# Turning to tokens by groups in four 64x64 tiles of TensorE

## The diff under test

Groups 1 to 3 of the first turn and groups 0 to 2 of the second are turned as a whole, image by image, in four 64x64 tiles (rows of an image by columns of a 64-token quarter). Each of the group's two banks then holds one image of all its four pairs. The others are turned as they were. Trace, gate and the scale of W1 are made in 64x64 tiles, one per image, with the weights laid out for it, and the block matrix of ones falls away. The order lists of four engines are laid anew.

```diff
+BY_IMAGE = (1, 2, 3), (0, 1, 2)
...
-        def tok_groups(ap):
-            return ap.rearrange("t p h (b c) -> t (p h b) c", c=C)
+        def tok_groups(n, j):
+            g, b = j // 2, j % 2
+            if g in BY_IMAGE[n]:
+                return tm[:, gsl(g), :, b * C:(b + 1) * C].rearrange("t p h c -> t (p h) c")
+            return tm[:, hsl(j), :, :].rearrange("t p h (b c) -> t (p h b) c", c=C)
...
+            def turn_group(n, g):
+                if n == 0:
+                    pe.wait_ge(s_x[2 * g], 16)
+                    pe.wait_ge(s_x[2 * g + 1], 16)
+                else:
+                    pe.wait_ge(s_x1, 2 * g + 2)
+                for p in range(GP):
+                    for h in range(2):
+                        at = (p * 2 + h) * C
+                        for quarter in range(2):
+                            tokens = h * HALF + quarter * C
+                            for b in range(2):
+                                rows, to = slice(b * C, (b + 1) * C), slice(quarter * C, (quarter + 1) * C)
+                                mm = nc.tensor.matmul(bank(2 * g + b)[to, at:at + C],
+                                                      xs[rows, g * GP + p, tokens:tokens + C],
+                                                      const("centre")[rows, rows], start=True, stop=True)
+                                if (p, h, quarter) == (GP - 1, 1, 1):
+                                    mm.then_inc(s_turn[n], 1)
...
+            def by_image(to, weights, moving):
+                for b in range(2):
+                    rows = slice(b * C, (b + 1) * C)
+                    mm = nc.tensor.matmul(to[rows, :], weights[rows, 0:C], moving[rows, :], start=True, stop=True)
+                return mm
...
-                nc.tensor.matmul(bank(2 * g)[:, AT_TRACE:AT_TRACE + GP], blk_ones[:, :], diag[:, gsl(g)],
-                                 start=True, stop=True).then_inc(s_tr, 1)
+                by_image(bank(2 * g)[:, AT_TRACE:AT_TRACE + GP], ones_f, diag[:, gsl(g)]).then_inc(s_tr, 1)
...
-                pe.wait_ge(s_norm[1], j + 1)
+                pe.wait_ge(s_norm[1], 2 * (j // 2) + 2 if j // 2 in BY_IMAGE[1] else j + 1)
...
-                    (turn, 0, 0), (turn, 0, 1), (turn, 0, 2), (turn, 0, 3), (turn, 0, 4), (turn, 0, 5), (turn, 0, 6),
-                    (token_mean, 0), (turn, 0, 7), (covariance, 0), (turn_back_part, 0, 0), (token_mean, 1),
+                    (turn, 0, 0), (turn, 0, 1), (turn_group, 0, 1), (turn_group, 0, 2), (turn_group, 0, 3),
+                    (token_mean, 0), (turn_back_part, 0, 0), (covariance, 0), (token_mean, 1),
...
             def add_beta(g):
 
+                act.wait_ge(s_turn[1], 2 * g + 2)
```

More of the change, by code:

```diff
@@ L58 @@
 _at = 0
-for _name, _width in (("w1", 2 * CR), ("w2", 128), ("b1", 1), ("b2", 1), ("gamma", 1), ("beta", 1),
+for _name, _width in (("w1", C), ("w2", C), ("b1", 1), ("b2", 1), ("gamma", 1), ("beta", 1),
                       ("Wr", E), ("br", E), ("ffn_b1", F), ("ffn_b2", C)):
@@ L97, in build @@
         mean_tok = sb("mean_tok", [128, 128])
-        blk_ones = sb("blk_ones", [128, 128])
         ident15 = sb("ident15", [128, C])
         w1_all = sb("w1_all", [128, E, F])
-        w1_max = sb("w1_max", [128, E])
-        w1_unit = sb("w1_unit", [E, 4])
-        w1_diag = sb("w1_diag", [E, E])
+        w1_max = sb("w1_max", [128, C])
+        w1_unit = sb("w1_unit", [128, 4])
+        w1_diag = sb("w1_diag", [128, E])
         w1_back = sb("w1_back", [E, F])
@@ L130, in build @@
         s = sb("s", [128, 2, PAIRS])
-        hdn = sb("hdn", [2 * CR, PAIRS])
+        hdn = sb("hdn", [128, PAIRS])
         gate_s = sb("gate_s", [128, 2, PAIRS])
@@ L288, in by_c @@
         def by_c(n, j):
-            return place(n, j).rearrange("t (a c) -> t a c", c=C)
+            at = bank(j) if j // 2 in BY_IMAGE[n] else place(n, j)
+            return at.rearrange("t (a c) -> t a c", c=C)
         def expert_numbers(engine_type, w):
@@ L375, in turn @@
                 mm.then_inc(s_turn[n], 1)
+            def turn_group(n, g):
[16 more added lines that the diff above has]
+                                    mm.then_inc(s_turn[n], 1)
             def token_mean(g):
-                if g == 0:
-                    pe.wait_ge(s_ones, 4)
                 pe.wait_ge(s_half, g + 1)
@@ L413, in covariance @@
                 mm.then_inc(s_cov, 1)
+            def by_image(to, weights, moving):
[3 more added lines that the diff above has]
+                return mm
             def trace(g):
+                if g == 0:
+                    pe.wait_ge(s_fill, 6)
                 pe.wait_ge(s_diag, g + 1)
-                nc.tensor.matmul(bank(2 * g)[:, AT_TRACE:AT_TRACE + GP], blk_ones[:, :], diag[:, gsl(g)],
-                                 start=True, stop=True).then_inc(s_tr, 1)
+                by_image(bank(2 * g)[:, AT_TRACE:AT_TRACE + GP], ones_f, diag[:, gsl(g)]).then_inc(s_tr, 1)
             def turn_w1():
@@ L423, in turn_w1 @@
                 pe.wait_ge(s_nsv[W1_GROUP], W1_AT)
-                nc.tensor.transpose(bank(2 * W1_GROUP)[0:E, AT_MAX:AT_MAX + C], w1_max[0:C, :], const("ident", C)[:, 0:C])\
-                    .then_inc(s_w1t, 1)
+                by_image(bank(2 * W1_GROUP)[:, AT_MAX:AT_MAX + C], w1_max, const("ident_c")).then_inc(s_w1t, 1)
             def spread_w1():
@@ L430, in spread_w1 @@
                 pe.wait_ge(s_nsv[W1_GROUP], W1_AT + 2)
-                nc.tensor.matmul(bank(2 * W1_GROUP)[:, AT_SCALE:AT_SCALE + E], ones_f[0:E, :], w1_diag[:, :],
-                                 start=True, stop=True)
+                by_image(bank(2 * W1_GROUP)[:, AT_SCALE:AT_SCALE + E], ones_f, w1_diag)
             def product(g, m):
@@ L476, in gate_hidden @@
                 pe.wait_ge(s_s, 2 * (g + 1))
-                nc.tensor.matmul(bank(2 * g)[0:2 * CR, AT_HDN:AT_HDN + GP], small("w1"), s[:, 1, gsl(g)],
-                                 start=True, stop=True).then_inc(s_g1, 1)
+                by_image(bank(2 * g)[:, AT_HDN:AT_HDN + GP], small("w1"), s[:, 1, gsl(g)]).then_inc(s_g1, 1)
             def gate_logit(g):
                 pe.wait_ge(s_hdn, g + 1)
-                nc.tensor.matmul(bank(2 * g)[:, AT_LOGIT:AT_LOGIT + GP], small("w2", 2 * CR), hdn[:, gsl(g)],
-                                 start=True, stop=True).then_inc(s_g2, 1)
+                by_image(bank(2 * g)[:, AT_LOGIT:AT_LOGIT + GP], small("w2"), hdn[:, gsl(g)]).then_inc(s_g2, 1)
             def turn_back(j):
-                pe.wait_ge(s_norm[1], j + 1)
+                pe.wait_ge(s_norm[1], 2 * (j // 2) + 2 if j // 2 in BY_IMAGE[1] else j + 1)
                 turn_pairs(place(1, j), j).then_inc(s_tback, 1)
             def keep_busy(turns, n=0):
-                pe.wait_ge(s_tl, 1)
+                pe.wait_ge(s_tl, 2)
                 for _ in range(turns):
@@ L501, in _ @@
             for step, *at in (
-                    (turn, 0, 0), (turn, 0, 1), (turn, 0, 2), (turn, 0, 3), (turn, 0, 4), (turn, 0, 5), (turn, 0, 6),
-                    (token_mean, 0), (turn, 0, 7), (covariance, 0), (turn_back_part, 0, 0), (token_mean, 1),
-                    (turn_back_part, 1, 0), (trace, 0), (covariance, 1), (token_mean, 2), (turn_back_part, 2, 0),
-                    (trace, 1), (product, 0, 0), (covariance, 2), (product, 0, 1), (token_mean, 3), (trace, 2),
-                    (product, 1, 0), (product, 0, 2), (covariance, 3), (product, 0, 3), (product, 1, 1), (trace, 3),
@@ L507, in _ @@
[L507 to L516, removed]
@@ L517, in _ @@
-                    (gate_logit, 3), (turn_back, 2), (turn_back, 3), (turn_back_part, 3, 1), (turn, 1, 6),
-                    (turn, 1, 7), (turn_back, 4), (turn_back, 5), (keep_busy, 8), (turn_back, 6), (turn_back, 7),
-                    (keep_busy, 6),
+                    (turn, 0, 0), (turn, 0, 1), (turn_group, 0, 1), (turn_group, 0, 2), (turn_group, 0, 3),
+                    (token_mean, 0), (turn_back_part, 0, 0), (covariance, 0), (token_mean, 1),
+                    (turn_back_part, 1, 0), (trace, 0), (covariance, 1), (turn_back_part, 2, 0), (token_mean, 2),
@@ new lines, in _ @@
+                    (product, 0, 0), (trace, 1), (covariance, 2), (product, 0, 1), (token_mean, 3), (trace, 2),
+                    (product, 0, 2), (product, 1, 0), (covariance, 3), (product, 1, 1), (product, 2, 0),
+                    (product, 0, 3), (trace, 3), (turn_back_part, 3, 0), (product, 1, 2), (product, 2, 1),
+                    (product, 0, 4), (product, 1, 3), (turn_w1,), (product, 0, 5), (product, 3, 0), (product, 1, 4),
+                    (product, 2, 2), (product, 0, 6), (product, 3, 1), (product, 1, 5), (first_vector, 0),
@@ new lines, in _ @@
+                    (product, 2, 3), (second_vector, 0), (product, 1, 6), (gate_hidden, 0), (product, 3, 2),
+                    (gate_logit, 0), (first_vector, 1), (spread_w1,), (product, 2, 4), (second_vector, 1),
```

(83 more changed lines are left out.)

## The program it belongs to

```python
x = x + conv(ln_c(x))       # LayerNorm over C = 64 channels, per token; x is (32, 64, 16, 16)
    # conv: cov = covariance over the 256 tokens (64x64 per image); 5 Newton-Schulz steps for its root;
    # s = mean of the root's rows; gate = sigmoid(w2 @ relu(w1 @ s + b1) + b2); result gate * ln_c(x)
t = to_tokens(x)
t = t + ffn(ln_t(t))        # LayerNorm over C again; a mixture of 8 experts, the top 2 per image,
                            # W1 (64 -> 128), gelu, W2 (128 -> 64); then LayerNorm with gamma, beta
x = from_tokens(t)
```

## Where the time went without the edit

| what | value |
|---|---|
| median of 3 executions | 125.56 us (124.17 to 125.97) |
| the profiled execution | 124.63 us |
| span of its profile | 122.3 us |
| PE, weight loads busy | 111.7 us (91%), 89.3 us (73%) |
| VectorE, ScalarE, GpSimd busy | 80.3, 83.9, 69.4 us |
| share of PE in the chain that ended last | 69% |
| turns to tokens (L373), PE busy | 17.2 us |
| granted clock of TensorE, mean | 0.991 |

### Its profile

One profiled execution on the slowest core, in us unless ns is written; L12 is line 12 of the kernel. 1 busy time (PEld: TensorE's weight loads), 2 busy tenths in 40 slices (PEclk: granted clock), 3 DMA queues, 4 the chain that ended last, 5 costly groups with the idle time before them and its releaser, 6 DMA issues.

```text
span 122.3 us, 3932 instructions
## 1 busy us (share of the span) xinstructions
PE 111.7 (91%) x1409; PEld 89.3 (73%) x1409; DVE 80.3 (66%) x214; ACT 83.9 (69%) x218; POOL 69.4 (57%) x111
## 2 busy tenths in 40 slices
PE   6989999999999999999897999899999999999621
PEld 6878877889897998989786977565776577666310
DVE  1069999976335667978999553265676566755961
ACT  4247334666864287389987586999989999999310
POOL 2079999423000289290885000879878888778360
PEclk9999999999999999999999999999999999999996
DMA  3999400000000000000222445324211211121122
GB/s 80 279 323 272 108 0 0 5 0 8 5 0 8 0 5 0 5 0 0 44 47 61 96 101 107 70 46 104 71 49 45 85 44 48 43 75 57 43 86 86
DMA packets 9841, 7.66 MB, mean 63 GB/s; under 512 B 992, under 2 KB 9568, under 8 KB 9824
## 3 DMA queue, kind: packets, MB, share of 16 engines
q1 hardware_dynamic: 9824, 7.43, 22.6%
HBM read 3.23 MB, written 2.10 MB: 44 GB/s over the span
## 4 chain that ended last, share of the span: by engine, by line
PE 69%; DVE 13%; ACT 4%; issue 4%; DMA 3%; POOL 3%; SPq 1%; DVEq 0%; POOLq 0%
PE ps L448 11%; PE ps L581 11%; PE ps L535 10%; PE ps L373 7%; PE ps L494 5%; PE ps L390 4%; PE ps L411 4%; PE ps L601 4%; PE ps L382 3%; DMA xs<-in_x 3%; DVE var L823 3%; PE ps L457 3%; DVE tm L828 2%; PE ps L591 2%; POOL zr_s L803 2%
## 5 line engine op out<-in xcount | busy, mean ns | idle before, releaser
L757 POOL TENSOR_TENSOR rstd<-var,minus_half 128x8 f32<-128x8 f32 x16 | 27.3, 1726 | 12.0 <-DVE var L823 12.0
L723 ACT ACTIVATE h_s<-ps,b_sel,back_sel 128x256 f32<-128x256 f32 x64 | 31.1, 574 | 2.4 <-PE ps L535 1.9
L794 POOL TENSOR_TENSOR w_s<-w_all,w_sel 128x64 f32<-128x64 f32 x64 | 17.6, 307 | 12.0 <-DVE onehot_w L1042 10.7
L803 POOL TENSOR_TENSOR zr_s<-zv_s,minus_half 128x4 f32<-128x4 f32 x16 | 16.1, 1008 | 7.4 <-DVE zv_s L1060 7.4
L373 PE MATMUL ps<-consts,xs 128*128 128x128 f32 x128 | 17.2, 283 | 1.2 <-DMA xs<-in_x 0.7
L581 PE MATMUL ps<-h_s,w_s 128*64 128x256 f32 x128 | 17.3, 391 | 0.4 <-DVE b_mix L1045 0.3
L373 PEld LDWEIGHTS ps<-consts,xs 128*128 128x128 f32 x128 | 15.3, 191 | 2.7 <-DVE xs L929 0.9
L448 PE MATMUL ps<-V,T 64*64 64x65 f32 (+1 forms) x448 | 17.1, 221 | 0.1
L535 PE MATMUL ps<-tl_split,w_split 128*128 128x256 f16 x128 | 16.8, 273 | 0.0
L1053 DVE SCALAR_TENSOR_TENSOR z_s<-ps,b_mix,tl_cm 128x256 f32<-128x256 f32 x16 | 7.7, 484 | 13.7 <-PE ps L581 13.7
L625 ACT ACTIVATE sq<-ps 128x512 f32<-128x512 f32 x16 | 9.6, 597 | 9.6 <-PE ps L373 9.5
(11 more groups left out here) (126 smaller groups left out, 185.8 us busy)
## 6 DMA issues: line engine op xcount, KB each, us to landing
xs<-in_x SPq DMA_DIRECT2D x8, 256.0 KB, 4.7
tl_split<-tl_half SPq DMA_DIRECT2D x32, 64.0 KB, 2.1
out_y<-xs SPq DMA_DIRECT2D x16, 128.0 KB, 1.7
w_all<-in_w SPq DMA_DIRECT2D x3, 256.0 KB, 7.3
smalls<-in_smalls SPq DMA_DIRECT2D x1, 178.0 KB, 6.2
consts<-in_consts SPq DMA_DIRECT2D x1, 97.5 KB, 3.8
consts<-in_consts SPq DMA_DIRECT2D x1, 64.0 KB, 1.8
```

Of the source, the lines that this page charges most:

```text
L723: a = nc.scalar.activation(h_s[:, r, b, k, :], ps_h[r][:, at:at + TOK], ACT.Gelu, scale=of_pair(back_sel, 2 * i + b)[:, k:k + 1], bias=of_ ...
L757: nc.gpsimd.tensor_tensor(rstd[:, n, j, :], var[:, n, j, :], minus_half[:, 0:4 * HP], ALU.pow)\
L794: a = nc.gpsimd.tensor_tensor(w2_s[:, r, b, k, :], w2_all[:, bass.ds(e, 1), :].rearrange("f e c -> f (e c)"), of_pair(w_sel, 2 * i + b)[:, ...
L803: nc.gpsimd.tensor_tensor(zr_s[:, r, :], zv_s[:, r, :], minus_half[:, 0:4], ALU.pow).then_inc(s_zr, 1)
```

## A guess before measuring

TensorE was taken to bound the kernel where the change acts. Gains of 1 us (first three groups) and 2.5 us (later three), trace and gate even, took 3.5 us off 125.56; predicted 122.2 us, between 118.8 and 126.2.

## On the chip

Run time went up by 2.6%.

The changed kernel takes 128.42 us (median of 4, 127.53 to 129.29); the kernel before took 125.36 in the same comparison. The ratio is 1.0261, with a 95% interval of 1.0209 to 1.0312: 2.6% slower. All ratios here leave disturbed runs out, while medians hold every run, so the two can differ by a microsecond. The profiled execution took 128.59 us, its span is 126.8 us, the mean granted clock 0.939 (0.991 before).

What follows compares the result with a forecast made beforehand.

Steps and rivals of the forecast that it cites:

- A pass in four tiles costs about half of one in two tiles: In the group turns: latency within a tile, shared by four tiles, so 64 passes need some 1.1 to 1.3 us.
- The 34 ns read for two tiles: Cost of a pass read from sixteen passes of a product in two tiles, 0.66 us, with the last drain taken off.
- the first three groups save 1 us of their 3: First turn: about 3 us of PE saved, partly hidden behind the input's arrival and GpSimd's roots; 1 us counted.
- The three later groups save 2.5 us: Second turn, where PE never rests: 2.5 us counted as gain from the three groups turned there.
- The strongest way to the other side: 34 ns a pass by issue in any tiling, groups waiting for both input halves, order holes: 127 us; slower given 0.10.

## Afterwards

### Why the prediction was wrong

The forecast was a gain of 3.4 us, to 122.2 (118.8 to 126.2); measured was a loss of 3.1, to 128.42.

- **A pass in four tiles costs about half of one in two tiles: right.** The forecast was 1.1 to 1.3 us for the 64 passes of a group; the trace has 1.16. What told it was that weight loads for different tiles began at the same time, and the reason given, a latency within a tile that more tiles share, fits: one tile begins a pass every 58 ns in both cases. The 34 ns read for two tiles were somewhat high; by the starts of the passes it is about 29.
- **The failing step: the first three groups save 1 us of their 3, hidden partly behind input and roots.** It reckoned with busy time, as if the instructions for it were always there. Counting weight loads and matmul passes as records, TensorE reached its 209th at 9.2 us instead of 14.6. The next block of instructions, 16 KB, moved only at 13.14 us, and after record 449 TensorE stood, for 2.6 us by the chain that ended last, in the middle of the token mean. Then its clock fell to 1.2 GHz from 15.7 to 19.1 us, so the work behind the hole ran slow as well. This is the main cause of the measured outcome. With the weight loads held back until the first turns were done, and nothing else altered, the block moved at 9.93 us, the hole was gone, and the changed kernel took 124.65 us instead of 128.42, a ratio to the kernel before of 0.988 (0.9836 to 0.9924) instead of 1.0261. The same hold in the kernel before changed nothing (0.9987). The first turn in small tiles, alone in the kernel before, took 130.42 us, and 125.51 with the hold. So the term that was put at 1 us of gain measured, alone, some 4.6 us of loss (ratio 1.0366).
- **Without the hole, that term is nothing.** The first turn by groups alone, with the hold, has a ratio of 1.0036 (1.0 to 1.0072). The first covariance waits for the tokens of group 0, which pass through ScalarE, GpSimd and VectorE: in the changed kernel with the hold their token mean starts at 12.03 us, 11.91 before, and the covariance at 13.83 in both (with the first turn alone and the hold, at 12.66 and 14.43). The turns of groups 1 to 3 lie beside that chain, so the time saved in them was hidden wholly and not partly.
- **The three later groups save 2.5 us, as TensorE never rests there: about that, or somewhat less.** With only the first turn undone, the rest of the change gained 1.65% (0.9835, interval 0.9756 to 0.9913), some 2.1 us (1.1 to 3.1), trace, gate and order lists included. With the hold, and with GpSimd's scaling of W1 cut into eight pieces, the whole change gained 1.5% (0.9853, interval 0.9804 to 0.9902), some 1.8 us. There the last Newton-Schulz product started at 49.02 us instead of 52.30, 3.3 us earlier, but the last scaling of tokens before the experts at 64.14 instead of 66.11, only 2.0 earlier. TensorE, busy all 8 us from 48 to 56 before, was busy 5.93 there, and VectorE 7.31 (6.77 before). The chain that ended last ran on TensorE from 47.9 to 56.8 us before; there it left TensorE at 48.8 and came back at 64.9. So the limit had gone over to the other engines, and TensorE does rest there once it is faster.
- **The strongest way to the other side** was named as a pass that costs 34 ns by issue, with holes from waits and order, 127 us. The time came nearer to it than to the forecast, but not by that way: the pass costs 15 to 18 ns, and the order lists did no harm (124.34 us with only the first turn undone).

Even without the hole the gain is 1.2% (0.988), some 1.5 us, less than half of the forecast.

Not settled: what the second fall of the clock costs (56.7 to 63.5 us in the changed kernel, where TensorE was busy 0.45 us of the microsecond from 56 to 57), why TensorE went on only 1.4 us after its block had landed (14.42 and 15.79 us; 14.12 and 15.51 with the first turn alone), and by what the loads hold the block up, the DMA engines or something else on the way. None of these was tried by itself.

### What to carry to other kernels

Cutting a matmul into small tiles multiplies the instructions (here 16 passes of a group became 64), and their blocks can come late behind the loads of data (here at 13.14 us, and at 9.93 with the weight loads held back). Where a tile change makes an engine pass its records sooner, while big loads are under way, count records against the blocks of the instruction queue, and let loads that are not needed yet go later. A hole between two passes of one matmul, with "issue" as its reason, is the sign to look for.

### What the runs showed of the hardware

- TensorE stood at the same record, the 449th, in both kernels with the hole. The first block is due near the 209th record: with no packet of a load on its way, in the kernel before with its weight loads held back, it moved at 14.68 us, 0.08 us behind that record. While loads were under way it moved 3.9 us behind that record. The Trainium skill ("Runtime: NRT & Kernel Launch", section "Instruction fetch mechanics") says that an engine's sequencer brings in 16 KB blocks of 256 instructions over a DMA queue of its own while it runs the one before, and that the cost is mostly hidden. The blocks of 16 KB agree with the trace, and so does the hiding in the kernel before; behind the loads, most of them of 256 KB, it was not hidden, and TensorE stood for 2.6 us.
- A VectorE operation on 4 elements a partition, from two tensors in SBUF, took 1.82 us instead of 0.16 while a GpSimd operation of 1.90 us ran that reads SBUF too, and 0.33 when that was cut into eight. The Trainium skill ("SBUF — State Buffer", section "SBUF: two separate sides") states that a VectorE operation with two SBUF inputs and a GpSimd operation that reads SBUF lock a shared pair of ports: the one that starts first has it for its whole instruction, and the other one blocks. The trace agrees: 44.77 + 1.82 is 46.59, and the GpSimd operation, which began at 44.68, ends at 46.58.
- The clock fell at 15.7 us, behind the 2.6 us in which TensorE did nothing, and stayed at 1.2 GHz for 3.4 us, although TensorE had work again at 15.8. In the first turn alone it stayed there for 6.8 us after a hole of 2.1 us.
